# A four-layer graph network on one core: loops on the engines against stages written out in full

## The chip, the cores and the metric

The kernel runs on one core of a Trainium2 chip, as one program. The engines are TensorE (PE, with its weight loads PEld), VectorE (DVE), ScalarE (ACT), GpSimd (POOL) and SyncE (SP, which here only issues DMAs); each works through its own list of instructions in order and waits for the others on semaphores. The metric is the device time of one execution in microseconds (us). The kernel before has a median of 5015.67 us over 3 runs (5013.23 to 5020.77).

## What is computed

50000 nodes with 128 features each, and 12500 directed edges sorted by destination. Four graph layers follow each other, each inside a residual and a layer norm. The reference, cut to what matters:

```python
def L0(x):                                   # weighted sum of neighbours, then an MLP
    agg = segment_sum(edge_weight[:, None] * x[src], dst, N)
    return relu((x + agg) @ W1 + b1) @ W2 + b2

def L1(node):                                # src and dst change roles here
    f = ssp(edge_attr @ We1 + be1) @ We2 + be2       # ssp = softplus - log 2
    agg = segment_sum((node @ Wn)[dst] * f, src, N)
    return node + ssp(agg @ W2 + b2) @ W3 + b3

def L2(x):                                   # largest message per node, 0 where there is none
    msg = concat([x[dst], x[src] - x[dst]], -1) @ W.T + b
    return where_finite(segment_max(msg, dst, N), 0.0)

def L3(x):                                   # three layers with batch norms over all nodes
    h, ea = x @ W_atom + b_atom, edge_attr @ W_bond + b_bond
    for i in range(3):
        agg = segment_sum(relu(h[src] + ea), dst, N)
        z = ((1 + eps[i]) * h + agg) @ W1[i] + b1[i]         # 128 -> 256
        z = relu(bn(z, g1[i], be1[i])) @ W2[i] + b2[i]       # 256 -> 128
        h = relu(bn(z, gn[i], bet[i]))
    return h @ W_out + b_out

for layer in (L0, L1, L2, L3):
    x = layernorm(x + layer(x))
```

## The kernel before

**Chunks.** Work goes in chunks of W = 512: DC = 98 chunks of nodes and CH = 25 chunks of edges. A chunk is four blocks of 128 rows, and most tiles are rings of NS = 4 buffers (`slot`). Edges touch few nodes, so most nodes in layers 0 to 2 need only the part of the layer that has no aggregate; the class `Front` (its tiles are named `f_`) does that for all 98 node chunks: load, transpose, two matmuls, two norms, store. Nodes with edges are done from the edge side.

**Stages, in order** (times are us from the start of the profiled span): constants and edge keys to 48; the ranking of the edges (tiles `rk_`) to 588; slot indices to 625; the edges of layer 0 (tiles `e_`) to 954; the edges of layer 1, with 50 of the 98 node chunks of `Front` beside them, to 1531; the source side of layer 1 (tiles `s_`) to 1743; the edges of layer 2 with the other 48 node chunks to 2265; then layer 3: first states to 2472, and three rounds of a column pass (tiles `pbn_`) and a gathering of states (tiles `gs_`), to 4562; the results by nodes (tiles `rn_`) to 4850; the results by slots (tiles `rs_`) to the end at 5021. Each of them is a block with its own semaphores, and ends when all its engines have.

**What sets the order.** In a stage each engine has a few functions, such as `turn`, `hide`, `project` on PE; a function gets `(c, j, s)`: the chunk, the turn of the ring and the slot, and the wait values and the DMA addresses are worked out from c and j. Three helpers lay these functions out, each with a lag in chunks, so that at step h a function with lag 2 works on chunk h - 2:

- `pipeline` (L80): one kind of chunk, in groups of `slots` steps. 25 edge chunks give groups 0 to 6.
- `weave` (L110): in the gathering of states, 98 node chunks, and every fourth step an edge chunk; groups of 16 steps.
- `blend` (L147): in the edges of layers 1 and 2, a node chunk at every step and an edge chunk at every second one (`every` = 2); groups of 8 steps.

Each of them has the same plan. The groups that start the pipeline are written out with Python integers as chunk numbers; the middle ones (`even + 1` to `last`) are one loop on the engine, `Fori`, with the group number `k` in a register; the last groups are written out again. In the loop the waits' values, the addresses and the ring's turn are register arithmetic on `k`. The main lines, here of `blend`:

```python
    for k in range(even):                       # L168
        group(k)
    begun = st.base + st.n
    group(even)
    per = st.base + st.n - begun
    with st.eng.Fori(even + 1, last) as k:      # L173
        st.base, st.n = begun + (k - even) * per, 0
        group(k)
```

Each engine has its own `even`, as its lags differ. `st.base + st.n` counts an engine's own steps, for waits on its own results.

A fourth helper, `unrolled` (L139), writes all steps out; PE in the first states uses it already. `Steps.loop` (L58) isn't used by these stages.

**DVE in the edges of layer 1** (`edge_layer1`, L1070; its `blend` is at L1209) goes through, at each step: `nf.invert` (L1801, a reciprocal of `f_sd`) and `nf.mix` (L1810) for a node chunk, `filt` (L1167) and `product` (L1177 on) for an edge chunk, `nf.sample`, `nf.weigh1`, `nf.sample2`, `copy` (L1161), `measure` (L1194, with the moments at L816 and L820), `nf.invert2` (L1839), `nf.mask` (L1846), `nf.offset` (L1854) and `nf.weigh2` (L1831). So a group starts with L1801 and ends with L1831. Groups 0 and 1 of DVE are written out, then the loop does one group of 8 node chunks in each of 4 turns, then the rest is written out. In the edges of layer 2 (`edge_layer2`, L1402, `blend` at L1530) the loop of DVE has 3 turns.

**Others that the text names:** L1326 and L1335, scan and filter of DVE in the source side of layer 1 (`source_layer1`, L1287); L974, the scan of DVE in the edges of layer 0; L654 and L668, the indirect DMAs of POOL in the ranking; L2147, the statistics of DVE in the gathering of states; L2604 and L2686, an addition of POOL and an offset of DVE in the results by nodes.

Of the kernel before, what the change touches and what calls it, by code (L numbers as in the profile page):

```python
# [16 lines left out]
CH = -(-E // W)  # L17
# [5 lines left out]
NS = 4  # L23
# [56 lines left out]
def pipeline(st, chunks, slots, *stages):  # L80

    most = max(lag for lag, _ in stages)

    def group(k):
        for h in range(slots):
            for lag, fn in stages:  # L90
                turn, slot = k + (h - lag) // slots, (h - lag) % slots
                chunk = slots * turn + slot
                if isinstance(k, int) and not 0 <= chunk < chunks:
                    continue
                fn(chunk, turn, slot)
    even, last = -(-most // slots), (chunks - 1) // slots
    for k in range(even):
        group(k)
    begun = st.base + st.n
    group(even)  # L100
    per = st.base + st.n - begun
    with st.eng.Fori(even + 1, last) as k:  # L102
        st.base, st.n = begun + (k - even) * per, 0
        group(k)
    st.base, st.n = begun + (last - even) * per, 0
    for k in range(last, (chunks - 1 + most) // slots + 1):
        group(k)


def weave(st, chunks, stages, others):  # L110

    span = NS * NS
    most = max(lag for lag, _ in stages + others)

    def group(k):
        for h in range(span):
            for lag, fn in stages:
                at = h - lag  # L120
                chunk, turn = span * k + at, NS * k + at // NS
                if not isinstance(k, int) or 0 <= chunk < chunks:
                    fn(chunk, turn, at % NS)
            for lag, fn in others:
                at = h - lag
                if at % NS == 0:
                    chunk, turn = NS * k + at // NS, k + at // span
                    if not isinstance(k, int) or 0 <= chunk < CH:
                        fn(chunk, turn, at // NS % NS)
    even, last = -(-most // span), min((chunks - 1) // span, (CH - 1) // NS)  # L130
    for k in range(even + 1):
        group(k)
    with st.eng.Fori(even + 1, last) as k:
        group(k)
    for k in range(last, (max(chunks - 1, (CH - 1) * NS) + most) // span + 1):
        group(k)


# [8 lines left out]
def blend(st, nodes, every, *stages):  # L147

    span = every * NS
    most = max(lag for lag, *_ in stages)

    def group(k):
        for h in range(span):
            for lag, fn, *edges in stages:
                at = h - lag
                if edges and at % every == 0:
                    chunk, turn, slot, limit = NS * k + at // every, k + at // span, at // every % NS, CH  # L160
                elif not edges:
                    chunk, turn, slot, limit = span * k + at, every * k + at // NS, at % NS, nodes
                else:
                    continue
                if not isinstance(k, int) or 0 <= chunk < limit:
                    fn(chunk, turn, slot)
    even, last = -(-most // span), min((nodes - 1) // span, (CH - 1) // NS)
    for k in range(even):  # L168
        group(k)
    begun = st.base + st.n  # L170
    group(even)
    per = st.base + st.n - begun
    with st.eng.Fori(even + 1, last) as k:  # L173
        st.base, st.n = begun + (k - even) * per, 0
        group(k)
    st.base, st.n = begun + (last - even) * per, 0
    for k in range(last, (max(nodes - 1, (CH - 1) * every) + most) // span + 1):
        group(k)


# [250 lines left out]
def rank_edges(nc, env, A, D):  # L431

    with ExitStack() as ctx:
# [22 lines left out]
        with nc.Block() as block:  # L456
            @block.sync
            def _(sp):
# [23 lines left out]
                def load_rows(c, j, s):  # L482
# [9 lines left out]
                    else:  # L492
                        sp.dma_start(row[:, s, :, 0:F], ev[bass.ds(c * W, W), :].rearrange("(g p) f -> p g f", p=P))\
                            .then_inc(row_in[s], 16)
                pipeline(Steps(sp, own), CH, NS, (0, load_meta))
                sp.wait_ge(made, 1)
                sp.dma_start(D["bounds"].rearrange("(h l) k -> h (l k)", l=W),
                             vv[0:HI, :, :].rearrange("h l k -> h (l k)")).then_inc(tables_out, 16)
                sp.dma_start(D["free"].rearrange("(h l) -> h l", l=W), free[0:HI, 0, :]).then_inc(tables_out, 16)
                pipeline(Steps(sp, own), CH, NS, (0, load_keys), (1, load_rows))  # L500

            def onehots(v, s, g, key, r):
# [4 lines left out]
            def _(v):  # L507
                st = Steps(v, own_v)

                def count_one(t, j, q):  # L510
# [3 lines left out]
                    if not (first(j) and q < V8):  # L514
                        v.wait_ge(counted, t + 1 - V8)
                    onehots(v, s, g, key, r).then_inc(onehot, 1)
                pipeline(Steps(v, own_v), VT, VS, (0, count_one))
                v.wait_ge(counted, VT)
                for key in range(2):
# [550 lines left out]
def edge_layer1(nc, env, A, D, base, nodes):  # L1070

    with ExitStack() as ctx:
# [14 lines left out]
        with nc.Block() as block:  # L1087
            @block.sync
            def _(sp):
# [25 lines left out]
                def store(c, j, s):  # L1115
                    sp.wait_ge(normed, c + 1)
                    sp.sem_inc(own, 1)
                    sp.dma_start(rows4(D["x2"], c + CH), xo[:, s, :, :]).then_inc(stored[s], 16)
                nf.begin_loads(sp)
                blend(Steps(sp, own), nodes, 2, (0, nf.load(sp)), (0, load, True), (0, load_edges, True),  # L1120
                      (2, load_factors, True), (2, load_ranks, True), (7, nf.store(sp)), (10, store, True))
                nf.end_stores(sp)
# [33 lines left out]
            def _(v):  # L1156
# [44 lines left out]
                def finish(c, j, s):  # L1201
                    v.wait_ge(rooted, c + 1)
                    if not first(j):
# [3 lines left out]
                    v.sem_inc(normed, 1)  # L1207
                nf.begin_vector(v)
                blend(st, nodes, 2, (3, nf.invert(v)), (3, nf.mix(v)), (4, filt, True), (6, product, True),  # L1209
                      (2, nf.sample(v)), (2, nf.weigh1(v)), (3, nf.sample2(v)), (1, copy, True), (3, measure, True),  # L1210
                      (4, nf.invert2(v)), (4, nf.mask(v)), (6, finish, True), (4, nf.offset(v)), (3, nf.weigh2(v)))
# [806 lines left out]
def gather_states(nc, env, D, i, z, prev, stats, slot_sums, z_sums):  # L2018

    scale, shift = prev  # L2020
    with ExitStack() as ctx:
# [16 lines left out]
        with nc.Block() as block:  # L2038
            @block.sync
            def _(sp):  # L2040
# [20 lines left out]
                def load_nodes(c, j, s):  # L2061
                    n = parts_of(c) * G
                    if not first(j):
                        sp.wait_ge(made, c + 1 - NS)
                        sp.sem_inc(own, 1)
                    sp.dma_start(zn[:, s, 0:n], columns(z, c, n)).then_inc(nodes_in[s], 16)
                weave(Steps(sp, own), DC, [(0, load_nodes)],
                      [(0, load_index), (3, load), (18, store)])
                for s in range(NS):
# [12 lines left out]
            @block.tensor  # L2082
            def _(pe):
                def turn(c, j, s):
                    pe.wait_ge(got[s], 64 * (j + 1))
                    if not (first(j) and s < 2):
                        pe.wait_ge(stated, c - 1)
                    transpose4(pe, env, ts[s % 2], hs[:, s, :, :]).then_inc(turned, 1)

                def multiply_slots(c, j, s):  # L2090
                    pe.wait_ge(totalled, c + 1)
                    if not (first(j) and s == 0):
                        pe.wait_ge(squared, c)
                    for k in range(2):
                        last = pe.matmul(px[k][:, :], env.w1[:, i, k * F:(k + 1) * F], zm[:, s, :],
                                         start=True, stop=True)
                    last.then_inc(slots_multiplied, 1)

                def multiply(c, j, s):
                    n = parts_of(c) * G  # L2100
                    pe.wait_ge(made, c + 1)
                    if not (first(j) and s < 2):
                        pe.wait_ge(measured, c - 1)
                    for k in range(2):
                        last = pe.matmul(p1[s % 2][k][:, 0:n], env.w1e[:, i, k * F:(k + 1) * F], h[:, s, 0:n],  # L2105
                                         start=True, stop=True)
                    last.then_inc(multiplied, 1)
                weave(Steps(pe, own), DC, [(2, multiply)], [(4, turn), (13, multiply_slots)])
# [669 lines left out]
```

## Time and profile before

| what | value |
|---|---|
| median of 3 runs | 5015.67 us (5013.23 to 5020.77) |
| the profiled execution | 5022.95 us, its span 5021.2 us |
| mean granted clock of PE in it | 0.84 |
| busy: PE, DVE, ACT, POOL | 3723.1, 3081.5, 2585.3, 1611.1 us |
| instructions in the span | 68671 |
| DMA | mean 157 GB/s, 788.84 MB |

The rows are read so: a row of a group of instructions gives its line, engine and operation, the tiles it writes and reads, and how long it took. In a timeline, the brackets at a row's end give how long the engine was idle before it, and after the arrow what ended that; `issue` means that the engine waited for nothing that the profile shows. The table of waits adds such idle times up by line. A table of windows gives the length of each stretch, busy time of the engines in it with the count of instructions, PE's granted clock, the busy share of the 16 DMA engines and the GB/s. Register arithmetic and branches are in no row.

### The profile page before, as it was taken

To read this page: it belongs to the slowest core of one execution; us is meant where nothing else is said; L and a number is where in the kernel's file an instruction comes from. 1 tells how busy PE (TensorE), PEld (TensorE's weight loads), DVE (VectorE), ACT (ScalarE), POOL (GpSimd) and SP (SyncE) were. 2 spreads that over 40 slices of the span, in tenths; PEclk is the share of its full clock that TensorE was granted. 3 is DMA by queue.
4 is the path that set the end of the run, shared out by engine and by line. 5 is a ranking of instruction groups with operands and counts; after the bars stand their busy time and mean duration, and the time that the engine had idled before them with its cause. 6 is when DMAs were issued, how large, how long until landed. Compare 5 with 4: busy or idle time off the path is not lost. (4 is left out here: it accounts for less than half of the span.)

```text
span 5021.2 us, 68671 instructions
## 1 busy us (share of the span) xinstructions
PE 3723.1 (74%) x13248; PEld 2135.0 (43%) x13248; DVE 3081.5 (61%) x10103; ACT 2585.3 (51%) x4786; POOL 1611.1 (32%) x1614
## 2 busy tenths in 40 slices
PE   6777356476664467766869998989998979997762
PEld 1222134355552355554435553434444434444652
DVE  6998556466665678873434446864555864336874
ACT  0133134466666756665534444645554644666873
POOL 0377466455540043426350002410001420002437
PEclk8798677788886688888989999999999989996555
DMA  0334234444434434438765556856566855446863
GB/s 26 98 107 106 38 99 109 103 124 125 122 100 126 121 111 122 122 100 233 201 203 180 182 183 225 267 180 208 201 204 221 268 178 176 154 152 205 273 217 114
DMA packets 711511, 788.84 MB, mean 157 GB/s; under 512 B 180390, under 2 KB 415110, under 8 KB 711220
## 3 DMA queue, kind: packets, MB, share of 16 engines
q1 hardware_dynamic: 654518, 684.04, 45.1%
q0 software_dynamic: 49600, 89.68, 6.4%
q10 hardware_dynamic: 7200, 13.11, 0.7%
q14 instruction: 142, 1.16, 0.1%
q8 instruction: 51, 0.84, 0.1%
HBM read 475.95 MB, written 313.99 MB: 157 GB/s over the span
## 5 line engine op out<-in xcount | busy, mean ns | idle before, releaser
L860 POOL DMA_INDIRECT gs_hs<-scratch_hr,gs_ix x200 | 208.1, 1041 | 1265.9 <-DMA gs_ix<-scratch_index 1220.2
L2498 DVE COPY pbn_z<-pbn_p 128x512 f32<-128x512 f32 (+1 forms) x294 | 202.7, 690 | 629.2 <-PE pbn_p L2467 629.0
L2467 PE MATMUL pbn_p<-pbn_y,l_w 128*128 128x512 f32 x1176 | 550.7, 591 | 0.0
L2418 ACT ACTIVATE pbn_y<-pbn_p,norm 128x512 f32<-128x512 f32 (+1 forms) x588 | 423.4, 769 | 181.9 <-PE pbn_p L2458 181.8
L1710 PE MATMUL f_po<-wts,f_hid 128*128 128x128 f32 (+1 forms) x784 | 206.0, 355 | 283.6 <-DVE f_vv L1810 283.6
L2105 PE MATMUL gs_p<-gs_h,l_w1e 128*128 128x512 f32 (+1 forms) x784 | 364.2, 608 | 56.1 <-ACT gs_h L2117 30.9
L2458 PE MATMUL pbn_p<-pbn_h,l_w1e 128*128 128x512 f32 (+1 forms) x784 | 371.6, 597 | 20.0 <-ACT pbn_h L2403 20.0
L2467 PEld LDWEIGHTS pbn_p<-pbn_y,l_w 128*128 128x128 f32 x1176 | 223.3, 190 | 278.6 <-issue 270.7
L2604 POOL TENSOR_TENSOR rn_x<-rn_x,bias_rows 128x512 f32<-128x512 f32 x98 | 124.4, 1269 | 644.7 <-DMA rn_x<-scratch_x 644.6
L2147 DVE BATCH_NORM_STATS2 node_stats<-gs_p 128x512 f32 (+1 forms) x392 | 247.3, 682 | 108.5 <-PE gs_p L2105 108.2
L1710 PEld LDWEIGHTS f_po<-wts,f_hid 128*128 128x128 f32 (+1 forms) x784 | 160.5, 254 | 317.7 <-issue 266.5
L654 POOL DMA_INDIRECT rk_bi<-scratch_bounds,rk_ki x200 | 197.3, 987 | 248.1 <-DMA rk_ki<-scratch_keys_i 187.5
L2403 ACT ACTIVATE pbn_h<-pbn_z,norm 128x512 f32<-128x512 f32 x196 | 158.8, 811 | 228.4 <-DMA pbn_z<-scratch_za 129.3
L630 ACT ACTIVATE rk_tab<-rk_tot 128x512 f32<-128x512 f32 x200 | 117.4, 596 | 307.7 <-PE rk_tot L604 155.4
L882 PE MATMUL rn_po<-wts,rn_h 128*128 128x128 f32 (+1 forms) x784 | 203.1, 441 | 95.4 <-ACT rn_h L2615 93.8
L2105 PEld LDWEIGHTS gs_p<-gs_h,l_w1e 128*128 128x128 f32 x784 | 143.4, 193 | 240.4 <-issue 160.8
L860 POOL DMA_INDIRECT e_xs<-scratch_x,e_ix x100 | 97.6, 976 | 459.9 <-DMA e_keep<-scratch_keep_d 424.3
L1769 ACT ACTIVATE f_x<-f_vv,f_off,f_sd 128x128 f32<-128x128 f32 x392 | 161.3, 483 | 148.1 <-DVE f_off L1854 146.3
L616 PE MATMUL rk_look<-rk_tab,rk_oht 128*128 128x512 f32 x400 | 233.3, 668 | 0.0
L882 PEld LDWEIGHTS rn_po<-wts,rn_h 128*128 128x128 f32 (+1 forms) x784 | 174.4, 327 | 124.4 <-ACT rn_h L2615 97.5
L860 POOL DMA_INDIRECT e_xd<-scratch_x,e_ix x200 | 191.8, 959 | 109.1 <-issue 53.6
L2117 ACT ACTIVATE gs_h<-gs_zn,norm 128x512 f32<-128x512 f32 x196 | 153.1, 805 | 134.6 <-PE gs_p L2105 112.7
(439 smaller groups left out, 9305.7 us busy)
## 6 DMA issues: line engine op xcount, KB each, us to landing
scratch_zb<-pbn_z SPq DMA_DIRECT2D x194, 256.0 KB
scratch_hr<-pbn_r SPq DMA_DIRECT2D x194, 256.0 KB, 2.4
scratch_x<-e_xo SPq DMA_DIRECT2D x100, 256.0 KB, 3.0
f_x<-in_x SPq DMA_DIRECT2D x97, 256.0 KB
scratch_x<-f_x SPq DMA_DIRECT2D x97, 256.0 KB
pbn_x<-scratch_x SPq DMA_DIRECT2D x97, 256.0 KB
gs_zn<-scratch_zb SPq DMA_DIRECT2D x97, 256.0 KB, 5.3
pbn_z<-scratch_zb SPq DMA_DIRECT2D x97, 256.0 KB
```

The source lines that it names most:

```text
L616: pe.matmul(look[r % 4][:, :], oht[:, r, :], tab[:, r % 4, :], start=True, stop=True)\
L654: pool.indirect_dma_start(out=bi[:, s, g, k, :], out_offset=None, in_=D["bounds"][:, :], in_offset=bass.IndirectOffsetOnAxis(ap=ki[:, s, g ...
L860: pool.indirect_dma_start(out=out[:, g, :], out_offset=None, in_=table, in_offset=bass.IndirectOffsetOnAxis(ap=ix[:, g * NIX + k:g * NIX + ...
L882: last = pe.matmul(out[0:parts, g * F:(g + 1) * F], cols[:, g * parts:(g + 1) * parts], w, start=True, stop=True)
L1710: pe.matmul(out[0:n, g * F:(g + 1) * F], self.hid[:, s, g * n:(g + 1) * n], self.env.w["L0_gnn_W2"], start=True, stop=False)
L1769: last = act.activation(self.x3[0:n, s, g, 0:F], self.vv[0:n, s, g, :], ACT.Identity, scale=self.sd2[0:n, s, g:g + 1], bias=self.off2[0:n, ...
L2105: last = pe.matmul(p1[s % 2][k][:, 0:n], env.w1e[:, i, k * F:(k + 1) * F], h[:, s, 0:n], start=True, stop=True)
L2147: last = v.bn_stats(stats[:, k, c, :], p1[s % 2][k][:, 0:n])
L2418: act.activation(y[:, s, k, 0:n], p1[s % 2][k][:, 0:n], ACT.Relu, scale=norm1[:, 0, k:k + 1], bias=norm1[:, 1, k:k + 1]).then_inc(own_a, o ...
L2458: last = pe.matmul(p1[s % 2][k][:, 0:n], w, h[:, s, 0:n], start=True, stop=True)
L2467: last = pe.matmul(p2[s % 2][:, 0:n], env.w2[:, i, k, :], y[:, s, k, 0:n], start=k == 0, stop=k == 1)
L2498: v.tensor_copy(z2[:, s, 0:n], p2[s % 2][:, 0:n]).then_inc(written, 1)
```

## The change

`pipeline`, `weave` and `blend` write every group out: the chunk number, the turn and the slot are Python integers everywhere, so that no engine has a loop, a branch back or a register value, and every wait value and address is a constant. The functions of the stages, their lags and their order stay as they are.

```diff
--- before.py
+++ after.py
@@ -83,28 +83,10 @@
 
 
 
-    most = max(lag for lag, _ in stages)
-
-    def group(k):
-        for h in range(slots):
-            for lag, fn in stages:
-                turn, slot = k + (h - lag) // slots, (h - lag) % slots
-                chunk = slots * turn + slot
-                if isinstance(k, int) and not 0 <= chunk < chunks:
-                    continue
-                fn(chunk, turn, slot)
-    even, last = -(-most // slots), (chunks - 1) // slots
-    for k in range(even):
-        group(k)
-    begun = st.base + st.n
-    group(even)
-    per = st.base + st.n - begun
-    with st.eng.Fori(even + 1, last) as k:
-        st.base, st.n = begun + (k - even) * per, 0
-        group(k)
-    st.base, st.n = begun + (last - even) * per, 0
-    for k in range(last, (chunks - 1 + most) // slots + 1):
-        group(k)
+    for h in range(chunks + max(lag for lag, _ in stages)):
+        for lag, fn in stages:
+            if 0 <= h - lag < chunks:
+                fn(h - lag, (h - lag) // slots, (h - lag) % slots)
 
 
 def weave(st, chunks, stages, others):
@@ -127,12 +109,7 @@
                     chunk, turn = NS * k + at // NS, k + at // span
                     if not isinstance(k, int) or 0 <= chunk < CH:
                         fn(chunk, turn, at // NS % NS)
-    even, last = -(-most // span), min((chunks - 1) // span, (CH - 1) // NS)
-    for k in range(even + 1):
-        group(k)
-    with st.eng.Fori(even + 1, last) as k:
-        group(k)
-    for k in range(last, (max(chunks - 1, (CH - 1) * NS) + most) // span + 1):
+    for k in range((max(chunks - 1, (CH - 1) * NS) + most) // span + 1):
         group(k)
 
 
@@ -164,17 +141,7 @@
                     continue
                 if not isinstance(k, int) or 0 <= chunk < limit:
                     fn(chunk, turn, slot)
-    even, last = -(-most // span), min((nodes - 1) // span, (CH - 1) // NS)
-    for k in range(even):
-        group(k)
-    begun = st.base + st.n
-    group(even)
-    per = st.base + st.n - begun
-    with st.eng.Fori(even + 1, last) as k:
-        st.base, st.n = begun + (k - even) * per, 0
-        group(k)
-    st.base, st.n = begun + (last - even) * per, 0
-    for k in range(last, (max(nodes - 1, (CH - 1) * every) + most) // span + 1):
+    for k in range((max(nodes - 1, (CH - 1) * every) + most) // span + 1):
         group(k)
 
 
```

(In `blend` and `weave`, `group` keeps its test for integers, which now always holds.) The file is 33 lines shorter from there on, so that L1801 becomes L1768, L1831 becomes L1798 and L1326 becomes L1293.

On all engines, the program before has 14928 instructions beside waits and register moves (PE 4159, DVE 5248, ACT 2613, POOL 940, SP 1968); after, 27385 (8459, 9530, 4732, 1668, 2996).

The order of DVE where its loop in the edges of layer 1 turns back, before: the last steps of a group, the branch back to the head of the loop, and the L1801 that starts the first group behind the loop. `ISA` rows with `REGISTER_ALU` rows work out values from `k`.

```order
L816 BN_STATS e_stats<-e_vv 128x6 x4
L817 REGISTER_ALU
L820 BN_AGGR e_mv<-e_stats 128x2 x4
L1198 REGISTER_ALU
L1839 RECIPROCAL f_sd<-f_sd 128x4
L1846 ISA
L1846 TENSOR_TENSOR f_sd<-f_sd,f_free 128x4
L1854 SCALAR_TENSOR_TENSOR f_off<-f_mv,f_sd 128x4
L1831 BN_AGGR f_mv<-f_stats 128x2 x4
L173 REGISTER_ALU
L173 COMPARE_AND_BRANCH
L1801 RECIPROCAL f_sd<-f_sd 128x4
```

The same place of DVE in the program of the change, at the border of two groups in the stretch that was the loop.

```order
L783 BN_STATS e_stats<-e_vv 128x6 x4
L787 BN_AGGR e_mv<-e_stats 128x2 x4
L1806 RECIPROCAL f_sd<-f_sd 128x4
L1813 TENSOR_TENSOR f_sd<-f_sd,f_free 128x4
L1821 SCALAR_TENSOR_TENSOR f_off<-f_mv,f_sd 128x4
L1798 BN_AGGR f_mv<-f_stats 128x2 x4
L1768 RECIPROCAL f_sd<-f_sd 128x4
L1777 SCALAR_TENSOR_TENSOR f_vv<-f_po,f_sd,bias_rows 128x128 x4
```

The work stands in the same order; the register rows and the branch between L1831 (now L1798) and L1801 (now L1768) are gone.

The second place is DVE at the head of its loop in the source side of layer 1, before: the chunk of L1335 (filter), L1326 (scan) and L825 (reciprocal), with the register rows between them.

```order
L102 ISA
L1334 REGISTER_ALU
L1335 SCALAR_TENSOR_TENSOR s_fs<-s_sp_r,s_sp_t 128x512
L1337 ISA
L1322 ISA
L1325 REGISTER_ALU
L1326 SCALAR_TENSOR_TENSOR s_agg<-s_keep,s_agg,s_tm 128x512
L1328 REGISTER_ALU
L1354 REGISTER_ALU
L1356 REGISTER_ALU
L825 RECIPROCAL s_sd<-s_sd 128x4
L826 REGISTER_ALU
```

After, in the same stretch:

```order
L1302 SCALAR_TENSOR_TENSOR s_fs<-s_sp_r,s_sp_t 128x512
L1293 SCALAR_TENSOR_TENSOR s_agg<-s_keep,s_agg,s_tm 128x512
L792 RECIPROCAL s_sd<-s_sd 128x4
L798 TENSOR_SCALAR s_xo<-s_vv,s_mv,s_sd 128x128 x4
L1309 SCALAR_TENSOR_TENSOR s_vv<-s_mr,s_po 128x512
```

Here, too, only the register rows went; the four instructions of DVE that were left between them follow each other directly.

## Rows read from the trace of the kernel before

**Rows 1.** Waits of DVE, edges of layer 1: us in total, times, longest.

```profile
DVE f_stats L1783 <- PE f_po L1712: 98.2, 50, 3.9
DVE f_sd L1801 <- issue: 17.4, 4, 5.8
```

**Rows 2.** Waits of DVE, edges of layer 2.

```profile
DVE f_sd L1801 <- issue: 5.4, 2, 2.7
```

**Rows 3.** Timeline of DVE, edges of layer 1: L1801 after two groups of steps.

```profile
1179.03 0.14 DVE L1801 RECIPROCAL f_sd<-f_sd 128x4 f32<-128x4 f32 x1
...
1199.27 0.38 DVE L1831 BATCH_NORM_AGGREGATE f_mv<-f_stats 128x2 f32<-128x6 f32 x4
1205.33 0.18 DVE L1801 RECIPROCAL f_sd<-f_sd 128x4 f32<-128x4 f32 x1 [5.69 <-issue]
```

**Rows 4.** Waits of all engines in 1195 to 1215 us.

```profile
PE f_po L1710 <- DVE f_vv L1810: 10.1, 1, 10.1
ACT f_hid L1739 <- PE f_ph L1698: 9.9, 1, 9.9
```

**Rows 5.** Windows of 8 L1801 (the last of 4), edges of layer 1.

```profile
1025.35:1106.37 81.02, 1.15 (x8) 0.83 0.45 133
1106.37:1188.70 82.33, 1.19 (x8) 0.83 0.44 131
1188.70:1278.00 89.30, 1.20 (x8) 0.81 0.41 120
...
1455.32:1495.99 40.67, 0.59 (x4) 0.83 0.29 79
sum 470.64, DVE 6.50; mean DVE 1.08
```

**Rows 6.** Windows of 8 L1801, edges of layer 2.

```profile
1816.03:1891.30 75.27, 1.22 (x8) 0.89 0.42 119
...
2129.03:2205.14 76.11, 1.24 (x8) 0.89 0.47 119
sum 389.11, DVE 6.22; mean DVE 1.25
```

**Rows 7.** Five windows of 4 L1326, source side of layer 1.

```profile
1574.77:1603.07 28.30, 5.12 (x4) 0.75 0.53 150
...
sum 145.17, DVE 25.60; mean DVE 5.12
```

**Rows 8.** Five windows of 4 L974, edges of layer 0.

```profile
688.22:736.84 48.62, 5.12 (x4) 0.79 0.45 117
...
sum 239.96, DVE 25.59; mean DVE 5.12
```

**Rows 9.** POOL in 314 to 573 us (ranking): busy, mean ns | idle before.

```profile
L654 POOL DMA_INDIRECT rk_bi<-scratch_bounds,rk_ki x133 | 130.9, 985 | 40.5 <-issue 40.5
L668 POOL DMA_INDIRECT scratch_edges<-rk_row,rk_res x67 | 67.1, 1002 | 20.4 <-issue 19.5 <-ACT rk_row L639 0.9
```

**Rows 10.** Windows of 32 L2147, gathering of states.

```profile
3105.77:3145.24 39.47, 20.20 (x32) 1.00 0.84 269
...
3224.70:3264.43 39.73, 20.20 (x32) 1.00 0.83 266
```

**Rows 11.** Windows of 4 chunks, column pass: PE, PEld, DVE, ACT, POOL.

```profile
2665.06:2682.29 17.23, 17.23 (x67) 9.38 (x65) 7.95 (x12) 8.18 (x12) 0.00 (x0) 1.00 0.54 183
...
3009.79:3027.02 17.23, 17.23 (x67) 9.38 (x66) 7.95 (x12) 8.18 (x12) 0.00 (x0) 1.00 0.55 191
```

**Rows 12.** Windows in the results by nodes, of 4, 4 and 88 chunks; L2686 alone.

```profile
4602.45:4613.18 10.73, 0.61 (x4) 0.50 0.83 272
4681.34:4693.85 12.51, 2.68 (x4) 0.50 0.80 264
4590.60:4844.25 253.65, 34.16 (x88) 0.50 0.84 273
```

**Rows 13.** The page, part 3: the queues that carry code.

```profile
q14 instruction: 142, 1.16, 0.1%
q8 instruction: 51, 0.84, 0.1%
```

## The prediction, made before the changed kernel ran

> **What bounds the kernel now.** The stages run one after the other, so a stage's gain is the program's gain. The question in each stage is whether a stretch in the loop runs slower than the same work written out, and the program before holds both kinds: each stage starts and ends written out. So I read, first, the waits of DVE in the two stages with the longest loops; then the timeline and all engines' waits at one such wait; then, stage by stage, windows of equal work on both sides of the loop's border.
>
> In the edges of layer 1 DVE mostly waits for PE, 98.2 us in 50 waits; but four times, 17.4 us together, it stands before L1801 and waits for nothing that the profile shows [rows 1]. In the edges of layer 2 the same happens twice, 5.4 us [rows 2]. L1801 starts every step, 50 times in the first stage; the timeline shows it right behind other work in the middle of a group, and 5.69 us late where L1831 ends a group and the loop turns back [rows 3]. Four groups in the loop make three turns back, three groups make two. The longest waits are 5.8 and 2.7 us, so the three turns of the first stage carry 17 of its 17.4 us. That is the place shown in the first pair of order rows: between L1831 and L1801 there stand only register arithmetic and the branch.
>
> This wait is on the path that sets the stage's end: in the 20 us around it, PE and ACT stand still as well, 10.1 and 9.9 us, because L1810 of DVE comes late [rows 4].
>
> **What the change removes, by stage.** Each sum is the loop's time less the same work at the written-out rate.
>
> *Edges of layer 1.* Eight node chunks take 81.02 us written out ahead of the loop; behind it four take 40.67, which is the same rate. In the loop they take 82.33 (without a turn back) and some 89 us in the three others [rows 5]. The loop's 32 chunks took 470.64 - 81.02 - 40.67 = 348.95, so that the three others average (348.95 - 82.33) / 3 = 88.9; at the written-out rate 4 x 81.02 = 324.08. Loss: 24.9 us. Of it 17.4 are the waits; the other 7.5 is PE and ACT getting under way again after each of them, and register work on DVE's list.
>
> *Edges of layer 2.* Loop: 389.11 - 75.27 - 76.11 = 237.73 us for 24 chunks [rows 6]; written out 3 x 75.27 = 225.81 or 3 x 76.11 = 228.33. Loss 9.4 to 11.9; I take the middle, 10.7, with 5.4 of it the waits.
>
> *Source side of layer 1.* Here no wait of this kind shows, but the stage's chunks hang on short instructions of DVE that follow each other, with register rows between them (the second pair of order rows). Four chunks take 28.30 us written out; the five windows, four of them in the loop, 145.17 [rows 7]: 145.17 - 5 x 28.30 = 3.7 us lost. Bounds 0 and 4; I take 3.7, as it is measured on the same work.
>
> *Edges of layer 0.* 239.96 - 5 x 48.62 = -3.1 us [rows 8]: the loop is no slower. I take 0 and keep the 3.1 as a bound on the side of a loss.
>
> *Ranking.* POOL bounds its middle: 200 indirect DMAs take 130.9 + 67.1 us, with 60.9 us between them, 258.9 of 259 us [rows 9]. What the loop costs DVE, PE or ACT there is hidden behind POOL: 0. If that cover were gone, DVE's short branch waits would show; they are bounded by the waits of rows 2, some 2.7 us each.
>
> *Gathering of states, column passes.* 39.47 written out against 39.73 in the loop [rows 10] and 17.23 against 17.23 [rows 11]: 0, PE being busy without a gap in the latter.
>
> *First states, results.* The first states and the results by nodes wait for transfers and for each other's chain of DVE and ACT; nothing in the loop shows there. The results by nodes have a term that the change doesn't aim at: four chunks take 10.73 us when L2686 of DVE is short and 12.51 when it is long (0.61 against 2.68 us for four), which it is when L2604 of POOL runs beside it. The 88 chunks took 253.65 us [rows 12]; all 22 sets of four short would be 236.1, all long 275.2. A shift of phase can so move the end by -18 to +22 us. I take 0, as nothing says which way, and keep a good part of it for the range.
>
> *What is added.* Instructions: 27385 for 14928, x1.83. What runs is the same work, so the engines' busy time stays. The code has to be fetched: 193 packets and 2.00 MB now [rows 13]; if all of it grew x1.83, some 160 packets and 1.7 MB more, 0.2% of the DMA engines' time, in stages where these are 29% to 84% busy: hidden, 0. How a fetch that isn't hidden would look is seen in rows 1 to 3; the written-out stretches of rows 5 to 8 show none. DMA issues and their order on SP and POOL stay the same, with constant addresses.
>
> **Weighed against a rule.** The Trainium skill (Advanced Engine Details and Errata, Control Flow Timing) gives a compare-and-branch about 108 ns. By it the five turns back would cost 0.5 us and not 22.8, and the program's gain would be near nothing; no row here shows a turn of these two loops at that price. The same skill (Runtime: NRT & Kernel Launch, Instruction fetch mechanics) says that a taken branch to code that is no longer held makes the engine wait for a fetch; the wait in rows 3, at the branch and nowhere else, agrees with that.
>
> **The sum.** 24.9 + 10.7 + 3.7 = 39.3 us. The profiled execution took 5022.95 us, 7.3 above the median: 5022.95 - 39.3 = 4983.65 on its scale, and 4976 on the median's.
>
> **The rivals.**
>
> *Only the waits go (4993 us).* If PE and ACT had caught up after each wait anyway, or if waits on constants cost as much as register work, 17.4 + 5.4 = 22.8 us go: 5015.67 - 22.8 = 4993. For it: the windows with a turn are 8 us longer than written out, and only 5.8 of these is the wait. Against it: PE's and ACT's idle is 10 us each, more than the wait [rows 4].
>
> *The wait isn't the branch's (5015 us).* If the idle before L1801 belonged to the border of groups, whatever ends it, the waits would stay, and the register work of 0 to 4 us alone would go. Against it: the borders between written-out groups, in the window of 81.02 us, show none [rows 5]. Or the two stages could end by a chain that the gain doesn't shorten, such as SP's loads or POOL's gathers: the windows speak against that, since all work of a step moves at the shorter rate. That the change doesn't do what it says is excluded by the order rows: no register row and no branch back is left on any engine. The price of a branch in the Trainium skill (Advanced Engine Details and Errata, Control Flow Timing) would lead to this case.
>
> *The code doesn't come in time (slower, 5052 us).* In the program before most stretches of the stages turn in loops, whose code need not come again. After, all code passes once, and some of the 160 further packets may come too late, above all in the stages whose DMA engines are 80% busy. The price of one is bounded by rows 2 and 3: 2.7 to 5.7 us. At 2.8 us, 14 late ones on the path eat up the gain of 39 us; this is the point from which it decides. One in six late, 27, costs 76: 5015.67 - 39.3 + 76 = 5052. Against it: groups of all stages are written out now and run at the loop's rate or faster, with the DMA engines 84% busy [rows 10] too.
>
> *The results by nodes fall into step (4958 us).* The forecast, and the 18 us of rows 12 too: 4976 - 18 = 4958. Nothing but chance speaks for it.
>
> **How the numbers follow.** The forecast 4976 us has 0.66; only the waits, 0.14; the results by nodes in step, 0.05; no change, 0.08; late code, 0.07. A measurement of this kernel can tell about 0.2%, 10 us, from no change: bounds 5005.6 and 5025.7. Faster: 0.66 + 0.14 + 0.05 = 0.85; the same 0.08; slower 0.07. The range leaves out no change and late code, 0.15, and some 0.05 at its ends. Below, 4955: the results by nodes in step, and 3 us for terms taken at 0. Above, 5003: only the waits go, and about half of the 22 us of rows 12, with the 3.1 of rows 8 in it.
>
> **What would show it right or wrong.** In the profile after: no idle of the kind `issue` before the reciprocal of `f_sd` (now L1768) in either stage; each eight node chunks in the edges of layer 1 at about 81 us, in those of layer 2 at 75 to 76; four chunks of the source side at 28.3; the other stages' windows as they were. The step "the waits go" is wrong if the idle stays at borders of groups; "PE and ACT get under way again" if the windows stay near 84 us. Late code would show as new idle of the kind `issue` of 2 us or more, on any engine, at places that share no line, and with more packets in the code queues than now. A time over 5005 with both stages shorter would mean that another stage gave it back: the windows of rows 7 to 12 tell which.

## The result

| | before | after |
|---|---|---|
| median | 5017.08 us (4 runs, 5013.23 to 5020.77) | 4977.25 us (4 runs, 4974.19 to 4980.54) |
| the profiled execution | 5022.95 us, span 5021.2 | 4980.54 us, span 4978.4 |

The ratio is 0.9921, with a 95% interval of 0.9904 to 0.9938: faster by 40 us, where 39.3 were forecast. The page of the changed kernel, its first line and the queues that carry code, which answer to [rows 13]:

```profile
span 4978.4 us, 57074 instructions
...
q8 instruction: 112, 1.84, 0.2%
q14 instruction: 219, 1.79, 0.1%
```

There are fewer instructions than before (68671), since the register arithmetic has gone, though the code is longer: 331 packets of it came, not 193. 3.63 MB for 57074 instructions are 64 bytes each, so that a packet of q14 (1.79 MB in 219, 8 KB) holds 128 instructions, and one of q8 (1.84 MB in 112, 16 KB) 256. That is an estimate from these rows; below it turns out to matter.

The waits of DVE in the edges of layer 1, the answer to [rows 1] (L1750 and L1768 were L1783 and L1801):

```profile
DVE f_stats L1750 <- PE f_po L1679: 98.1, 49, 3.9
...
DVE f_sd L1768 <- ACT f_sd L1714: 4.0, 2, 3.7
```

DVE waits for PE as long as before. L1768 now waits for ACT, twice, and nowhere without a cause. The windows of eight L1768 in the edges of layer 1, the answer to [rows 5]:

```profile
1022.66:1104.20 81.54, 1.15 (x8) 0.83 0.45 132
1104.20:1186.72 82.52, 1.16 (x8) 0.83 0.44 130
1186.72:1268.12 81.40, 1.19 (x8) 0.83 0.45 132
1268.12:1350.61 82.49, 1.16 (x9) 0.83 0.44 130
1350.61:1432.08 81.47, 1.19 (x9) 0.83 0.45 132
1432.08:1472.68 40.60, 0.58 (x4) 0.83 0.30 79
sum 450.02, DVE 6.42; mean DVE 1.07
```

450.02 for 470.64: 20.6 us gone. The same sums for the edges of layer 2, five windows of eight L1768 [rows 6], and for the source side of layer 1, five of four L1293 [rows 7]:

```profile
sum 378.77, DVE 6.10; mean DVE 1.22
...
sum 142.05, DVE 25.60; mean DVE 5.12
```

389.11 - 378.77 = 10.3 us and 145.17 - 142.05 = 3.1 us. Together 34.0 of the 42.8 us by which the two spans differ. The rest lies in other stages, in small pieces: L2686 of the results by nodes (now L2653) ran from 4578.0 to 4858.7 us and now runs from 4538.0 to 4816.9, so that 40.0 us were gained ahead of it, 6 of them outside the three stages, and 1.8 us in it.

### The profile page after: what moved, and what is told of

Read it like the earlier page. It is cut to its first block and busy times, and to the rows that moved or that the text cites. A ratio compares the mean times of both kernels' runs of the same rounds, so it can differ in the third digit from the quotient of the medians.

```text
span 4978.4 us, 57074 instructions
## 1 busy us (share of the span) xinstructions
PE 3717.3 (75%) x13248; PEld 2130.4 (43%) x13248; DVE 3078.9 (62%) x10103; ACT 2586.9 (52%) x4786; POOL 1610.5 (32%) x1614
## 3 DMA queue, kind: packets, MB, share of 16 engines
q8 instruction: 112, 1.84, 0.2%
q14 instruction: 219, 1.79, 0.1%
## 5 line engine op out<-in xcount | busy, mean ns | idle before, releaser
L827 POOL DMA_INDIRECT gs_hs<-scratch_hr,gs_ix x200 | 210.6, 1053 | 1259.2 <-DMA gs_ix<-scratch_index 1213.5
L2114 DVE BATCH_NORM_STATS2 node_stats<-gs_p 128x6 f32<-128x512 f32 x392 | 247.4, 682 | 110.4 <-PE gs_p L2072 110.4
L827 POOL DMA_INDIRECT e_xs<-scratch_x,e_ix x100 | 96.3, 963 | 447.7 <-DMA e_keep<-scratch_keep_d 412.6
L827 POOL DMA_INDIRECT e_xd<-scratch_x,e_ix x200 | 191.0, 955 | 107.2 <-issue 54.5
```

The costliest lines, as they stand in the source:

```text
L827: pool.indirect_dma_start(out=out[:, g, :], out_offset=None, in_=table, in_offset=bass.IndirectOffsetOnAxis(ap=ix[:, g * NIX + k:g * NIX + ...
L2114: last = v.bn_stats(stats[:, k, c, :], p1[s % 2][k][:, 0:n])
```

## The experiments

The theory was that DVE's loops alone cost this time: at a turn back it waits for code that it no longer holds, and its register rows lengthen each step. The rivals: the wait belongs to the branch or to the stage, and the other engines' loops cost as much. The trace of before has a first hint. Of its 6 us from 1199.4 to 1205.4, the wait of [rows 3], the DMA view lists the code queue:

```profile
q14 instruction: 2, 0.02, 0.6%
```

Two packets of code land while DVE stands still. Between them, the trace has the register row at the loop's head (L173, of the kind that the views leave out): it starts 2.8 us after the branch back has ended, and L1801, the next instruction, 3.0 us after that. In the same stretch of the next run no packet lands.

**Two instructions more.** Nothing is written out; the code of DVE is only moved by two places.

```diff
+                for _ in range(2):
+                    v.sem_inc(nf.spare, 1)
                 nf.begin_vector(v)
                 blend(st, nodes, 2, (3, nf.invert(v)), (3, nf.mix(v)), (4, filt, True), (6, product, True),
```

> The kernel before, loops and all, with two semaphore increments of no use ahead of DVE's list in the edges of layer 1, so that the 381 instructions of its loop body lie two places later in the program. Theory (the wait at the turn back is the fetch of code that is no longer held; code comes in packets of 8 KB, which I estimate at 128 instructions, and the two extra instructions move the body from four such packets into three): the three waits of 5.7 us before L1803 in the edges of layer 1 are gone though the loop is still there; the 44 node chunks from the third group's start to the end take about 453 us, not 471; the edges of layer 2 keep their two waits of 2.7 us; time about 5017 - 18 = 4999 us. Weaker form of it (the head's second fetch alone goes): three waits of about 2.9 us, time about 5007. Rival (the wait belongs to the branch or to register work, wherever the code lies): three waits of 5.7 us, 5017 us as before.

Measured: 5002.77 us (9 runs), ratio 0.9973 (0.9963 to 0.9983). Waits of DVE, in the edges of layer 1, then of layer 2:

```profile
DVE f_sd L1803 <- issue: 0.9, 4, 0.3
...
DVE f_sd L1803 <- issue: 5.6, 2, 2.9
```

The windows of eight L1803 in the edges of layer 1, from the first of the loop on:

```profile
1106.56:1188.90 82.34, 1.19 (x8) 0.83 0.44 130
1188.90:1271.26 82.36, 1.19 (x8) 0.83 0.44 129
1271.26:1355.25 83.99, 1.20 (x8) 0.82 0.43 127
1355.25:1437.58 82.33, 1.20 (x8) 0.83 0.44 129
...
sum 454.04, DVE 6.51; mean DVE 1.09
```

The three waits shrank from 5.7 to 0.3 us. The first of these windows holds no turn back, the other three hold one each: two of them take 82.3 us like the first, and the third, 83.99, holds a pair of chunks at a lower granted clock, of which more below. Register rows and branch are all there. The whole program is 15 us faster for two instructions that do nothing: the theory's strong form. The rival of the branch falls.

**76 and 84 places.** The same edit, with other counts.

> The kernel before with 76 semaphore increments of no use in the same place. By the count of the program, the head of DVE's loop in the edges of layer 1 then lies in the middle of a packet of code, with a body over four packets, and the head of the loop in the edges of layer 2 is the last instruction of a packet. Theory: the two stages change places: three waits of 2.7 to 2.9 us before the reciprocal of f_sd in the edges of layer 1 (8.5 us together, 17 before), and two of 5.7 us in the edges of layer 2 (11.4, 5.4 before); time 5017 - 9 + 6 = about 5012 to 5016 us. Rival (the length of the wait belongs to the stage, its body or its traffic): 5.7 and 2.7 us as before, 5017 us.

Measured for 76: 5017.11 us, ratio 1.0 (0.9989 to 1.0012); waits before L1803 of 8.6 us in three in the edges of layer 1, as the theory said, but 5.4 in two in the edges of layer 2, which it did not. The count had an error: eight unconditional branches between the two loops, which the trace does not hold. Hence:

> As with 76 increments, but 84: the earlier count took eight branches that the trace of DVE does not hold for instructions between the two loops, so that the head of the second loop lay eight places short of a packet's end. Theory: the edges of layer 1 again one fetch per turn (three waits of 2.8 to 3 us); the edges of layer 2 two per turn, two waits of 5.6 to 6 us. Rival (the second fetch belongs to the edges of layer 1 alone): 2.8 to 3 us in both.

With 84 (one run, 5016.79 us) the two rows, edges of layer 1 and of layer 2, are

```profile
DVE f_sd L1803 <- issue: 8.7, 3, 3.0
...
DVE f_sd L1803 <- issue: 12.5, 3, 6.3
```

So the length of the wait goes with the place of the loop's head in the packets: some 2.9 us where the head and what follows it lie in one packet, twice that where the head is a packet's last instruction, in either stage. That packets land does not tell the two apart: in the edges of layer 2 of the kernel before, a further one lands 4.1 us after the first branch back, but there DVE has gone on at 2.75 us. The trace bears out the places. From one branch back of DVE to the next it holds 381 records in the edges of layer 1 and 443 in those of layer 2, and from the head of the first loop to that of the second 1580, each loop counted once: 12 packets of 128 and 44. If the first head is a packet's last instruction before the shift, the second is one 84 places later.

With 84 the edges of layer 1 took 460.41 us, 10 less than before, where the waits shrank by 8.7. With 76 they took 470.04 us all the same: the halved waits were made up for by pairs of node chunks without a turn, up to 21.0 us each and not 20.5, by two of the pairs with a turn, 25.0 us and not the 23.4 that the wait explains, and by one more pair at a lower granted clock, of which more below. Why the pairs changed is open.

**DVE's loops alone, and all but DVE's.** The changed kernel with loops on DVE in the three stages (`blend_loop` and `pipeline_loop` are the old functions), and the kernel before with DVE written out there:

```diff
-                blend(st, nodes, 2, (3, nf.invert(v)), (3, nf.mix(v)), (4, filt, True), (6, product, True),
+                blend_loop(st, nodes, 2, (3, nf.invert(v)), (3, nf.mix(v)), (4, filt, True), (6, product, True),
...
-                pipeline(st, CH, NS, (2, filt), (0, scan), (3, finish), (2, measure))
+                pipeline_loop(st, CH, NS, (2, filt), (0, scan), (3, finish), (2, measure))
```

> The changed kernel, but DVE alone keeps its loops in the edges of layers 1 and 2 and in the source side of layer 1; PE, ACT, POOL and SP stay written out. Theory (the loss is DVE's: waits for code at the turn back, and register work on its list): edges of layer 2 lose 10 us again with two waits of 2.7 us or more, four chunks of the source side take 29.3 us, not 28.3 to 28.6; in the edges of layer 1 the body lies so that it begins near a packet's start and ends with the first instruction of its fourth packet, so that none to one fetch per turn is lost, 0 to 12 us. Time 4977 + 10 + 3 + (0 to 12) = 4990 to 5002 us. Rival (the loss needs the loops and the register work of the other engines as well, PE's or SP's above all): 4977 to 4983 us, the source side at 28.3 to 28.6.

> The kernel before, with DVE alone written out in the edges of layers 1 and 2 and in the source side of layer 1; every other loop stays, the other engines' in these stages too. Theory (the loss is DVE's): no wait without a cause before the reciprocal of f_sd; eight node chunks at 81 to 82.5 us in the edges of layer 1, at 75 to 77 in those of layer 2, four chunks of the source side at 28.3 to 28.6; time 5017 - 21 - 10 - 3 = 4983 us, and the last 6 us of the change's gain are then elsewhere. Rival (the other engines' loops bound the stages too): 4995 to 5017 us.

Measured: loops on DVE alone, 5014.84 us (ratio to before 0.9996, 0.9987 to 1.0005); DVE alone written out, 4980.6 us (0.9928, 0.9914 to 0.9941). The sums over the edges of layer 1, loops on DVE first, then DVE written out:

```profile
sum 468.50, DVE 6.50; mean DVE 1.08
```

```profile
sum 449.53, DVE 6.35; mean DVE 1.06
```

Both ways it is DVE: its three loops bring back 38 of the 40 us, and leaving them out while PE, ACT, POOL and SP keep all their loops gives 37, with eight node chunks at 81.0 to 82.3 us in the edges of layer 1 and no wait without a cause before the reciprocal, as expected. The first came out above the range that was expected (5002), since the edges of layer 1 lost 18 us, with three waits of 2.9 us and pairs of node chunks without a turn at up to 20.9 us, and those of layer 2 lost 14. Their waits together are 14.5 us of this; why the pairs took longer is open here as well.

**All but the two stages written out.** `pipeline` and `weave` as in the change, `blend` as before.

> The complement of the run before: every stage is written out, but the edges of layers 1 and 2, which keep their loops on all engines. Theory (the loss is DVE's, in these two stages and the source side of layer 1): by the count of the program the loop of DVE in the edges of layer 1 lies as it did in the run with DVE's loops alone, so that one fetch of 2.8 to 3.1 us shows per turn there and in the edges of layer 2; of the change's gain only the source side's 3 us comes, 28.3 to 28.6 us for four chunks; time 5010 to 5016 us. Rival (every stage's loops cost a share, the long stages of layer 3 too): 4995 to 5003 us.

Measured: 5007.09 us, ratio 0.998 (0.9971 to 0.9989), 11 us below its kernel before, and below what was expected. Waits of 8.1 and 5.8 us in the two stages; the source side at 142.25 us for 20 chunks, 3 less; and the edges of layer 1 at 460.78, 10 less, with one fetch per turn for two and no pair at the lower granted clock in the loop. These 13 us leave nothing of the 11 for the other stages' loops: a new place of the first loop gave what was not expected. That holds by the medians. The profile is of an execution of 4997.10 us, where some 15 us more are gained in other stages; but the profile of the next run (4996.26 us) gains 18 us there, though its loops in them are those of before, so that the 15 need be no effect of loops.

**Two groups per turn.** In the edges of layer 1, DVE:

```diff
-    with st.eng.Fori(even + 1, last) as k:
-        st.base, st.n = begun + (k - even) * per, 0
-        group(k)
+    with st.eng.Fori(0, (last - even - 1) // 2) as i:
+        for u in range(2):
+            k = i * 2 + (even + 1 + u)
+            st.base, st.n = begun + (k - even) * per, 0
+            group(k)
```

> The kernel before, but the loop of DVE in the edges of layer 1 does two groups per turn: two passes and one turn back, for four and three, with the same register arithmetic for each group. Theory (each turn back costs its fetches, here two, since the head lies where it lay; the register work costs 0.25 us per two chunks): one wait of 5.8 us before the reciprocal of f_sd, not three; the 44 node chunks take 470.6 - 2 x 5.7 = 459 us; time about 5017 - 11 = 5006 us. Rival (the loss comes with each group in a loop, whatever the number of turns): 470 us and 5017.

Measured: 5008.71 us, ratio 0.9981 (0.9972 to 0.999). The wait of DVE in the edges of layer 1, and the windows of eight L1837, the loop from the second to the fifth of them:

```profile
DVE f_sd L1837 <- issue: 5.9, 2, 5.6
```

```profile
1101.68:1185.67 83.99, 1.19 (x8) 0.82 0.43 128
1185.67:1267.76 82.09, 1.16 (x8) 0.83 0.45 130
1267.76:1355.55 87.79, 1.19 (x8) 0.81 0.41 122
1355.55:1437.62 82.07, 1.16 (x8) 0.83 0.44 130
...
sum 457.31, DVE 6.46; mean DVE 1.08
```

One turn is left, in the row of 87.79; the other groups take 82.1, or 84.0 with a pair at a lower granted clock. The loss goes with the turns, not with the groups.

**The same in another stage.** The results by nodes, whose DVE loop has 63 instructions and no such wait, with seven and with six groups per turn:

```diff
-                    pipeline(Steps(v, own), count, NS, (2, invert), (1, add), (2, offset), (1, sample), (1, measure))
+                    pipeline_many(Steps(v, own), count, NS, 7, (2, invert), (1, add), (2, offset), (1, sample), (1, measure))
```

> The kernel before, but the loop of DVE in the results by nodes does seven groups per turn: 423 instructions by the count of the program, over four packets of code, and two turns back. Theory (any loop of DVE whose code spans four packets waits for its head at each turn): two waits of 2.7 to 3 us without a cause before the reciprocal of rn_sd, where the kernel before has none in this stage. Rival (the waits belong to the two stages that blend nodes and edges): none.

> As with seven groups per turn in the results by nodes, but six: 363 instructions over three packets of code by the count of the program, and again two turns back. Theory (a loop whose code spans three packets is still held at the turn, one over four is not): no wait without a cause before the reciprocal of rn_sd; the stage takes as long as before, but for the 1.8 us per four chunks that L2686 of the kernel before makes. Rival (what counts is doing several groups per turn): two waits of 3.6 to 4.6 us, as with seven.

Each ran once, for its trace. With seven, a wait of DVE in 4560 to 4860 us:

```profile
DVE rn_sd L2715 <- issue: 8.2, 2, 4.6
```

and the timeline at the first of the two turns:

```profile
4675.93 0.38 DVE L2709 BATCH_NORM_AGGREGATE rn_mv<-rn_stats 128x2 f32<-128x6 f32 x4 [0.15 <-DVE rn_stats L2701]
4679.92 0.18 DVE L2715 RECIPROCAL rn_sd<-rn_sd 128x4 f32<-128x4 f32 x1 [3.61 <-issue]
```

With six there is no such row; the longest wait without a cause in this stretch is 0.2 us. 423 instructions wait at each turn, 363 do not. Several groups per turn are no harm in themselves. The two waits, 3.6 and 4.6 us, are longer than the 2.7 to 3 that were expected. In this stage the DMA engines are busier (a share of 0.84 over the 88 chunks of [rows 12], 0.41 in the third window of [rows 5]), and the first packet of code starts 1.85 and 2.85 us after the branch, not 1.0 to 1.4 as at the other turns that wait; that the one makes the other is argued, not shown.

## Why the prediction was right, and where it was not

*The place and the mechanism.* The waits of rows 1 to 3 are what the prediction took them for, and they go. The rule of the Trainium skill that spoke against the change (Advanced Engine Details and Errata, Control Flow Timing: about 108 ns for a compare-and-branch) holds here only where no code has to come: the wait of up to 0.3 us per turn after the shift by two places is of its order, and the same turn took 5.7 us two places earlier. What the Trainium skill says of a taken branch to code that is not held (Runtime: NRT & Kernel Launch, Instruction fetch mechanics) agrees with the kernels that moved or resized a loop. It gives blocks of 16 KiB, which the packets of q8 are; the trace shows packets of 8 KB on q14, the queue that served DVE in its waits, and the measurement decides.

*The term of the edges of layer 1* was too large, 24.9 for 20.6, and its split was wrong. Beside the waits, the prediction put 7.5 us down to PE and ACT getting under way again and to register work. Pairs of chunks in the kernel before, windows of two L1801 in the loop (the first without a turn, the second with one, then the next pair):

```profile
1127.16:1147.67 20.51, 0.29 (x2) 0.83 0.45 131
1188.73:1214.83 26.10, 0.32 (x2) 0.80 0.35 103
1214.83:1236.99 22.16, 0.29 (x3) 0.77 0.42 120
1236.99:1257.49 20.50, 0.29 (x2) 0.83 0.44 130
```

and in the changed kernel:

```profile
1083.93:1104.20 20.27, 0.29 (x2) 0.83 0.46 133
1164.81:1186.72 21.91, 0.28 (x2) 0.77 0.41 122
```

A turn costs 26.10 - 20.51 = 5.6 us here, the wait and nothing more: PE and ACT were on time again at once. Their 10 us of idle time in [rows 4], which the prediction held against this, are there by half without a turn, as 16 us of the changed kernel (1184 to 1200) show:

```profile
PE f_po L1677 <- DVE f_vv L1777: 5.9, 2, 4.4
ACT f_hid L1706 <- PE f_ph L1665: 5.3, 1, 5.3
```

10.1 - 4.4 and 9.9 - 5.3 are 5.7 and 4.6 us, no more than the wait. In this the rival "only the waits go" was nearer.

The size of the term was missed by the rate that the prediction took for written-out code. The pairs of 22.16 us, two in the loop of before, look like an aftermath of the turn, but the granted clock of PE, which changes between 1.2 and 2.4 GHz, was lower in them on the mean (0.77 of full speed, not 0.83), and the changed kernel has two such pairs as well, where nothing turns back. The window of 81.02 us holds none. So the loop's 32 chunks, written out, take 82.52 + 81.40 + 82.49 + 81.47 = 327.88 us and not 324.08, and the term is 348.95 - 327.88 = 21.1 us. The waits are 17.1 of it.

How the other 4.0 divide is open. A pair without a turn takes 20.51 us in the loop and 20.27 written out, and 16 times this difference, 3.8 us, could be register work. But with its slow pairs, the changed kernel's mean pair takes 327.88 / 16 = 20.49 us too. Where the waits are gone or fewer, the loop less its waits takes 331.02 - 0.9 = 330.1 us (shift by two) and 335.94 - 5.9 = 330.0 us (two groups per turn), 2.2 more than the changed kernel. So register work and slow pairs together cost 2 to 4 us, and no run shows whether the turns bring on the slow pairs or the lower clock makes them slow.

*The edges of layer 2 and the source side* came as worked out: 10.3 for 10.7, 3.1 for 3.7.

*What was taken at 0* gave 8.8 us in the two profiles, 5.8 by the medians. No wait is seen that went there. DVE written out alone measured 37 of the 40 us, so that all other loops are worth some 3 us, less than a comparison of these kernels resolves. That the missing 5 us of the three stages and the surplus elsewhere cancelled is luck; the range would have held either.

*Late code.* 138 packets more, and no new wait is seen for them: after, no wait of DVE that lacks a cause is longer than 0.3 us. The longest on ACT (4.5 us at L1917) and POOL (9.8 us at L827) stand at lines that had them before, with 5.2 and 10.3 us (L1950 and L860). The sum at ACT's line is larger, 36.4 us for 21.9, but before, another 17.3 us at it were put down to a DMA. In the edges of layer 1 the loop's 381 instructions, a group, take 82 us, so that a packet's 128 last some 27 us, against the 2.9 us that a packet takes when DVE waits for it. That straight code has time to come, and a turn back has not, is argued from these two numbers; no run made straight code late.

## What to carry to other kernels

An idle time that ends at a loop's first instruction and waits for nothing in the profile was a fetch of code here, and may be one elsewhere: look for code packets in that window, and for the loop's length on that engine. Writing out the one engine's loop that shows it gave nearly all that writing out everything gave. In pricing a stretch against its written-out twin, look at the granted clock row by row first: the one window that stood for written-out code here was free of slow pairs, and the written-out loop was not.

## What the runs showed of the hardware that was not expected

Two idle instructions ahead of a loop of 381 made the program 15 us faster, since DVE's code then needed no fetch at its turns in that stage. In the trace of before, just five turns back take over 1 us to the loop's head, the three and two of the edges of layers 1 and 2; all others, of every engine, take 0.3 us or less. Counted by the trace's records, with the first head as a packet's last instruction, the loops of DVE over three packets of 128 instructions (363 and, shifted by two, 381) had no wait; over four and more (381, 423, 443, and 758 with two groups per turn) each turn waited, 2.7 to 3.1 us where the head alone had to come, 5.6 to 6.3 where a second packet had to, 3.6 and 4.6 in the results by nodes. The ranking's loop fits: its 354 records per turn, 64 of them reads of an accumulator, lie in three packets by the same count, and it has no wait. And the written-out DVE needs no more code traffic than the loops: with DVE alone written out, q14 carried 131 packets, with all loops 142.
